# Three of ten products of modes and weights moved from VectorE to GpSimd

## The edit

GpSimd makes the products `n` = 2, 5 and 8 of each layer, VectorE the other seven. GpSimd's are counted by a semaphore of their own (`s_prg`), GpSimd waits for VectorE's modes (`s_next`) and, as VectorE did, for the sum that frees the ring buffer; TensorE waits for the semaphore of the engine that made the product. Operands, results and their order in the sums are as before.

```diff
+        POOLED = (2, 5, 8)
+        PRV, PRG = SC + (LAYERS - 1) * (WID - len(POOLED)), (LAYERS - 1) * len(POOLED)
...
                 def mode_sums(l):
                     done = i * PR + (SC + (l - 1) * WID)
                     for n in range(WID):
-                        pe.wait_ge(s_pr, done + (n + 1))
+                        before = sum(p <= n for p in POOLED)
+                        if n in POOLED:
+                            pe.wait_ge(s_prg, i * PRG + (l - 1) * len(POOLED) + before)
+                        else:
+                            pe.wait_ge(s_pr, i * PRV + (SC + (l - 1) * (WID - len(POOLED))) + (n + 1 - before))
...
-                V.drain()
+                V.drain().then_inc(s_next, 1)
                 done = i * PR + (SC + (l - 1) * WID)
                 dve.wait_ge(s_wsp, i * (3 * WSP) + (16 + l * WSP))
                 for n in range(WID):
+                    if n in POOLED:
+                        continue
                     if n >= 4:
                         dve.wait_ge(s_sum, done + (n - 3))
                     products(ring[n % 4], wspec[:, n * 240:n * 240 + 240], fsb[:, n, :]).then_inc(s_pr, 1)
...
+            def pooled_products(i, l):
+                done = i * PR + (SC + (l - 1) * WID)
+                pool.wait_ge(s_wsp, i * (3 * WSP) + (16 + l * WSP))
+                pool.wait_ge(s_next, i * (LAYERS - 1) + l)
+                for n in POOLED:
+                    if n >= 4:
+                        pool.wait_ge(s_sum, done + (n - 3))
+                    w = wspec[:, n * 240:n * 240 + 240].rearrange("p (o f) -> p o f", o=WID)
+                    f = fsb[:, n, :].rearrange("p (r f) -> p r f", r=2)
+                    nc.gpsimd.tensor_tensor(ring[n % 4].rearrange("p (r o f) -> p r o f", r=2, o=WID),
+                                            w.unsqueeze(1).to_broadcast([128, 2, WID, MODES]),
+                                            f.unsqueeze(2).to_broadcast([128, 2, WID, MODES]), ALU.mult).then_inc(s_prg, 1)
...
             for i in range(nb):
                 spread_of(i * 2 + 1)
+                for l in range(1, LAYERS):
+                    pooled_products(i, l)
                 pool.wait_ge(s_col, i * 6 + 2 * (LAYERS - 1))
```

More of the change, by code:

```diff
@@ L277, in program @@
         s_t0 = sem("x1_turned"); s_tr = sem("unit_turned"); s_x0 = sem("x1_columns"); s_col = sem("columns_transformed")
-        s_ft = sem("rows_turned"); s_f = sem("modes_summed"); s_pr = sem("products"); s_sum = sem("products_summed")
+        s_ft = sem("rows_turned"); s_f = sem("modes_summed"); s_pr = sem("products"); s_prg = sem("products_of_gpsimd"); s_next = sem("next_modes_ready"); s_sum = sem("products_summed")
         s_ot = sem("modes_mixed"); s_g = sem("inverse_rows"); s_gA = sem("inverse_rows_kept_scalar")
@@ L737, in image @@
                 for n in range(SC):
-                    pe.wait_ge(s_pr, i * PR + (n + 1))
+                    pe.wait_ge(s_pr, i * PRV + (n + 1))
                     for g in range(G):
```

## The program it belongs to

```python
xf = jnp.fft.rfft2(x).reshape(Bb, G, WID, Hh, Wf)      # G = 4 groups, WID = 10 channels
lo = jnp.einsum('bgixy,gioxy->bgoxy', xf[:, :, :, :M1, :M2], w1c)        # M1 = M2 = 12
hi = jnp.einsum('bgixy,gioxy->bgoxy', xf[:, :, :, Hh - M1:, :M2], w2c)
...
out_ft = out_ft.at[:, :, :, :M1, :M2].set(lo)
out_ft = out_ft.at[:, :, :, Hh - M1:, :M2].set(hi)
return jnp.fft.irfft2(out_ft.reshape(Bb, G * WID, Hh, Wf), s=(Hh, Ww))
```

## Baseline

| | us |
|---|---|
| three runs | 2078.65 (median), 2071.08, 2258.09 |
| the profiled execution | 2069.79 |
| its span on the slowest core | 2068.0 |
| TensorE busy (matmul) | 1956.9 (95%) |
| ScalarE busy | 1361.9 (66%) |
| VectorE busy | 938.5 (45%) |
| GpSimd busy | 17.7 (1%) |

### Its profile

How to read it: one execution, slowest core, us unless ns; L and a number is a source line. 1 busy time by engine, 2 the same in 40 slices (tenths; PEclk the granted TensorE clock), 3 DMA queues, 4 the chain that set the end, 5 groups by cost and what they waited for, 6 DMA issues and landing times.

```text
span 2068.0 us, 66109 instructions; the slowest of 8 cores (2053.4 to 2068.0 us)
## 1 busy us (share of the span) xinstructions
PE 1956.9 (95%) x30756; PEld 780.6 (38%) x30756; DVE 938.5 (45%) x1316; ACT 1361.9 (66%) x1325; POOL 17.7 (1%) x26
## 2 busy tenths in 40 slices
PE   3699999999999999999999999999999899999998
PEld 1155552222245553222224555322223555522222
DVE  5867751222357773122256766222236677511111
ACT  1154439999834446999955432899993544399997
POOL 1000000000000000000000000000000000000000
PEclk9899999999999999999999999999999999999999
DMA  8211111222051010132122111013104111100000
GB/s 201 66 43 27 27 33 29 51 60 30 11 121 26 22 28 19 45 67 38 17 58 77 27 27 34 17 44 69 26 15 102 33 27 28 33 1 16 12 16 11
DMA packets 63546, 84.48 MB, mean 41 GB/s; under 512 B 10816, under 2 KB 59936, under 8 KB 61088
## 3 DMA queue, kind: packets, MB, share of 16 engines
q1 hardware_dynamic: 62552, 77.41, 16.2%
q10 hardware_dynamic: 720, 2.84, 0.4%
HBM read 63.36 MB, written 16.85 MB: 39 GB/s over the span
## 4 chain that ended last, share of the span: by engine, by line
PE 87%; DVE 4%; ACT 4%; DMA 2%; issue 1%; DVEq 1%; SPq 1%; ACTq 0%
PE PS L755 26%; PE PS L766 23%; PE PS L692 9%; PE PS L700 8%; PE PS L645 7%; PE PS L583 4%; PE PS L525 4%; PE PS L607 2%; PE PS L535 1%; ACT hmem L835 1%; PE PS L623 1%; PE PS L663 1%; DMA hmem<-x_d 1%; PE PS L628 1%; ACT work L842 1%
## 5 line engine op out<-in xcount | busy, mean ns | idle before, releaser
L842 ACT ACTIVATE work<-PS 128x512 f32<-128x512 f32 x608 | 575.4, 1028 | 43.1 <-PE PS L755 43.1
L755 PE MATMUL PS<-hmem,single 32*128 32x512 f32 x4096 | 567.0, 637 | 6.7 <-ACT work L842 4.4
L755 PEld LDWEIGHTS PS<-hmem,single 32*128 32x128 f32 x4096 | 167.3, 183 | 406.5 <-ACT work L842 114.9
L766 PE MATMUL PS<-work,f2w 128*32 128x512 f32 x2432 | 297.4, 599 | 0.0
L835 ACT ACTIVATE hmem<-PS 128x2048 f32<-128x2048 f32 x132 | 248.0, 1878 | 60.7 <-PE PS L700 43.0
L1219 DVE SCALAR_TENSOR_TENSOR work<-PS,work 128x512 f32<-128x512 f32 x132 | 91.3, 692 | 397.2 <-PE PS L766 397.2
L1132 DVE STREAM_TRANSPOSE work<-hmem 128x2048 f32<-128x2048 f32 x108 | 238.5, 2275 | 50.0 <-ACT hmem L835 49.9
L842 ACT ACTIVATE gst<-PS 128x512 f32<-128x512 f32 (+1 forms) x256 | 249.3, 1037 | 0.0
L813 ACT ACTIVATE gst<-PS 128x264 f32<-128x264 f32 x80 | 29.3, 423 | 300.8 <-PE PS L623 191.6
L700 PE MATMUL PS<-late,gst 24*128 24x256 f32 x2816 | 192.4, 408 | 0.0
L700 PEld LDWEIGHTS PS<-late,gst 24*128 24x128 f32 x2816 | 135.4, 191 | 100.2 <-issue 77.2
(11 more groups left out here) (142 smaller groups left out, 1429.7 us busy)
## 6 DMA issues: line engine op xcount, KB each, us to landing
work<-in_x SPq DMA_DIRECT2D x184, 128.0 KB, 2.5
wspec<-in_spec_w SPq DMA_DIRECT2D x96, 90.0 KB, 2.1
hmem<-x_d SPq DMA_DIRECT2D x16, 528.0 KB
x_d<-work SPq DMA_DIRECT2D x64, 128.0 KB, 3.2
wspec<-in_spec_w SPq DMA_DIRECT2D x96, 60.0 KB, 2.1
work<-x_d SPq DMA_DIRECT2D x48, 64.0 KB
wspec<-x_d SPq DMA_DIRECT2D x48, 64.0 KB
out_x<-work SPq DMA_DIRECT2D x48, 64.0 KB
```

The lines of the kernel that those rows point to most:

```text
L755: mm = nc.tensor.matmul(PS[:, fc_bank(p, r), :], block_w[32 * r:32 * r + 32, k, g, :], unit(u)[32 * r:32 * r + 32, g, :], start=True, stop ...
L766: mm = nc.tensor.matmul(PS[32 * c:32 * c + 32, bank, :], f2w[:, k, g, :], act(p)[:, c, :], start=first, stop=not first, tile_position=(0, ...
L842: nc.scalar.activation(act(p)[:, strips, :], PS[:, bank:bank + (3 if rest else 1), :], ACT.Silu).then_inc(s_silu, 1)
```

## A guess before measuring

VectorE and TensorE were taken as nearly equal limits in the mixing. Taking turns adds 1.87 us, the tail saves 0.35: about 1.5 us per layer, 18 us in all, from about 2075 to 2093 us, range 2066 to 2108.

## Measured

Run time went up by 1.4%.

The changed kernel is slower: the ratio to the kernel before is 1.0138, 95% interval 1.0111 to 1.0164. The executions compared took 2105.19 and 2103.82 us, against 2071.08, 2078.65 and 2081.23 us of before; two more of the changed kernel (2259.28 and 2329.65 us) and one of before (2258.09 us), in which dies ran at a lower clock, are left out, so the median over all four of the changed kernel, 2182.24 us, says nothing about the change. The forecast of 2093 us had the direction right and was 11 to 12 us too low.

What follows compares the result with a forecast made beforehand.

Steps and rivals of the forecast that it cites:

- That the two engines take turns: In the mixing, VectorE's and GpSimd's products mostly alternate, both reading two SBUF operands: 1.87 us more per layer; 6 chances in 10.
- The cost of a product on GpSimd: In the mixing, each of GpSimd's three products was estimated to take 1.2 us, between scalings of 0.67 and 1.85 us.
- The products' length: In each layer's mixing, seven VectorE products at 0.578 us and three GpSimd products at 1.2 us need 7.65 us.
- The tail of sums: TensorE's sums after the mixing's last product shrink by about 0.35 us, the double sum no longer sitting close to the end.
- That nothing changes elsewhere: Outside the mixing no term was counted: the whole 18 us came from about 1.5 us per layer in the mixing.
- The way to the other side: In the mixing, both engines run side by side at 1.2 us per GpSimd product; TensorE's 5.0 us limit, about 2067 us.
- The range: For the whole kernel's time, 2066 to 2108 us around the predicted 2093 us.

## Afterwards

### Why the prediction was right in its direction and too low

The kernel became slower because VectorE's products, which read two operands from SBUF, and GpSimd's products, which read there too, take turns instead of running side by side. The mixing of modes, ten products and TensorE's sums of them, twelve times on each core, grew by this from 6.62 to 8.58 us, 23.4 us in all.

**That the two engines take turns: right, and the main cause.** The prediction gave it 6 chances in 10 without a row of the trace for it. In the changed kernel VectorE's product took up to 1.68 us beside a GpSimd product instead of 0.65 us. With VectorE's modes read from PSUM instead of SBUF and GpSimd's three products unchanged, VectorE's products took at most 0.656 us, the mixing went from 8.58 to 6.22 us, and the kernel from a ratio of 1.0138 to 0.9960 [0.9931, 0.9989]. With GpSimd writing constants instead of multiplying, VectorE's products also stayed at 0.654 us. GpSimd's small additions, which touch other tiles, were drawn out as well, from 0.34 to 0.77 us, where they now fall beside VectorE's products. So the 23.4 us that the mixing lost come from VectorE's reading two SBUF operands while GpSimd reads there. The Trainium skill, "SBUF — State Buffer", Practical consequences, says that a VectorE instruction with two SBUF inputs contends with a GpSimd instruction that reads SBUF, not with one that only writes; both halves agree with these runs.

**The cost of a product on GpSimd: right, in part by luck.** It was estimated at 1.2 us between bounds of 0.67 and 1.85 us, and no row chose between them; alone, with all ten on GpSimd, a product took 1.21 us. The Trainium skill, "GPSIMD Engine Reference", section 3.1, gives 4497 ns for an addition of two operands with 2048 elements, by which 480 would be about 1.05 us, an estimate; the measurement decides, 1.21 us for one and one every 1.17 us.

**The products' length: a little too long.** For seven products on VectorE and three on GpSimd 7.65 us were forecast; measured were 7.21 us, against 5.78 us for ten on VectorE. Before, VectorE's products followed each other every 0.578 us, so one GpSimd product adds (7.21 - 7 x 0.578) / 3 = 1.05 us; the rest of its 1.21 us passes beside VectorE.

**The tail of sums: wrong, and this is the step that failed.** The prediction let the sums behind the last product shrink by 0.35 us, because product 7, whose sum takes twice the matmuls, would no longer come close to the end. They grew by 0.52 us, from 0.85 to 1.37 us: GpSimd's product 8 went ahead of VectorE's product 7, which came 1.0 us late, and with it three sums were left for the end. With GpSimd on products 0, 3 and 6 instead, nothing stands in front of 7, 8 and 9, the tail was 0.8 us again, the mixing 8.02 us and the ratio 1.0117 [1.0094, 1.0140]. So the mixing lost 1.95 us where 1.5 us was forecast, 23.4 us in all where 18 us was. The tail was 0.87 us longer than forecast and the products 0.44 us shorter; that the sum came as close as it did is partly luck.

**That nothing changes elsewhere: not so.** About 6 us of the 29.4 us by which the mean span of die 0 (cores 0 to 3) rose lie outside the mixing. TensorE's mean granted clock on that die fell at the same time from 0.9892 to 0.9862, worth up to 6.5 us (1 minus the clock, times the span). The prediction put this term at nothing without a reason; why the clock fell, and whether it is all of the 6 us, is open.

**The way to the other side: its limit was about twice the real one.** Had the two engines run side by side, a TensorE without waits was said to gain at most 0.75 us per mixing. In the kernel where GpSimd only writes, TensorE summed without a break and the mixing took 6.25 us, a gain of 0.37 us. The prediction set the 5.75 us from the first matmul's start to the last one's end against 5.0 us of weight loads alone; without a wait the weight loads took 5.12 us, and the last matmul ended 0.27 us behind its weights, 5.39 us. So even without contention the move had about 4.4 us to bring.

**The range.** The executions compared, 2103.82 and 2105.19 us, lie inside 2066 to 2108 us, close to its upper end. The likeliest time, 2093 us, was 11 to 12 us too low: about 5 us in the mixing, by the tail, and about 6 us outside it.

### What to carry to other kernels

Before work is moved from VectorE to an idle GpSimd, compare what both read while they run side by side: here, with both operands of each product in SBUF, a GpSimd product of 1.21 us added 1.05 us to VectorE's row, and the same pair ran side by side as soon as VectorE's second operand came from PSUM. Ask also what the relieved engine would have gained, from the next limit behind it (here 0.37 us of 6.62), before paying for the move. A slow product late in the order cost twice here, once in the turn and once in the sums that piled up behind it: 8.58 us with GpSimd on products 2, 5 and 8, 8.02 us with it on 0, 3 and 6.

### What the hardware showed that was not expected

VectorE's products overlap each other by about 0.07 us when they follow back to back (0.65 us each, one every 0.578 us before), and yet GpSimd got its turn after a single one. In one mixing of the changed kernel (times in us from the span's start) GpSimd's first product began at 162.33, beside VectorE's product 0, and ended at 164.00, 1.06 us after that one; VectorE's next, begun at 162.85, was held until 164.52. A held product of VectorE ended about 0.5 us after GpSimd's each time (164.52 against 164.00, 167.27 against 166.75, 168.88 against 168.35), less than the 0.65 us that it takes alone. And a product on GpSimd that takes 1.21 us alone lengthened the row of products by only 1.05 us.
